# Swiglu experts of a transformer tower: order of the three factors, and how far the gate and up products run in front

### What is the reference?

```python
flat = _rmsnorm(x, ln2_w).reshape(-1, Cx)
probs = jax.nn.softmax(flat @ router_w.T, axis=-1)
tp, ti = jax.lax.top_k(probs, TOPK)                     # TOPK = 2
tp = tp / (jnp.sum(tp, axis=-1, keepdims=True) + 1e-09)
weights = jnp.sum(tp[..., None] * jax.nn.one_hot(ti, NE, dtype=flat.dtype), axis=1)
out = jnp.zeros_like(flat)
for e in range(NE):                                     # NE = 8
    hh = jax.nn.silu(flat @ w1[e].T) * (flat @ w3[e].T)
    out = out + weights[:, e:e + 1] * (hh @ w2[e].T)
return x + out.reshape(Bx, Tx, Cx)
```

### Which lines change?

VectorE now multiplies silu by up first, and this product frees the score buffer; the spread gate comes second, and this product frees the ring buffer. VectorE makes the first product two rounds in front of the second. The gate and up products run four rounds in front instead of two: those of rounds 2 and 3 stand where four unread products stood. ScalarE rounds hidden two rounds behind its silu instead of one, so that the silu of round 1 comes ahead of the rounding of the gates.

```diff
@@ -1265,7 +1265,7 @@
 
                     def gate_and_up(n):
                         if n >= 2:
-                            pe.wait_ge(sem("M_hidden"), n - 1)
+                            pe.wait_ge(sem("M_gated"), n - 1)
                         for w, done in enumerate((sem("M_gate"), sem("M_up"))):
                             up(S[n % 2][:, half(w)], m_lo[:, w, n % NQ, :], m_hi[:, w, n % NQ, :], n // NQ).then_inc(done, 1)
 
@@ -1275,19 +1275,20 @@
                     gate_and_up(1)
                     keep_busy(6)
                     spread_gates("M")
-                    keep_busy(4)
+                    gate_and_up(2)
+                    gate_and_up(3)
                     pe.wait_ge(sem("M_gates_lo"), 2)
                     spread("M", 0, 0, 0)
                     for n in range(2 * NQ + SPLIT):
                         m = n + 1
                         if m < 2 * NQ:
                             if m >= 2:
-                                pe.wait_ge(sem("M_gated"), m - 1)
+                                pe.wait_ge(sem("M_hidden"), m - 1)
                             spread("M", m, m % NQ, m // NQ)
                         if n >= SPLIT:
                             down("M", n - SPLIT, NQ, m_down)
-                        if n + 2 < 2 * NQ:
-                            gate_and_up(n + 2)
+                        if n + 4 < 2 * NQ:
+                            gate_and_up(n + 4)
                     sum_by_token("M")
                     if more:
                         pe.wait_ge(sem("x_loaded"), 16)
@@ -1498,16 +1499,16 @@
                             act.wait_ge(sem(f"{name}_down"), per_half * (j + 1))
                             copy(context_sum[:, half(j)], C[j][D:P, :]).then_inc(sem(f"{name}_sum_copied"), 1)
 
-                    for n in range(2 * NQ + 1):
+                    for n in range(2 * NQ + 2):
                         if n < 2 * NQ:
                             act.wait_ge(sem("M_gate"), n + 1)
                             if n >= 3:
                                 act.wait_ge(sem("M_gated"), n - 2)
                             fn(activated[:, n % 3, :], S[n % 2][:, half(0)], ACT.Silu).then_inc(sem("M_silu"), 1)
-                        if n == 0:
+                        if n == 1:
                             gates_hi("M")
-                        else:
-                            hidden_hi("M", n - 1)
+                        elif n:
+                            hidden_hi("M", n - 2)
                     experts_sum("M", NQ)
                     if more:
                         round_tokens(act, next_tokens)
@@ -1947,19 +1948,27 @@
                     step(v.tensor_scalar(gs[:, 0], gs[:, 0], 1e-9, None, ALU.add))
                     step(v.reciprocal(gs[:, 0], gs[:, 0]))
                     v.tensor_tensor(gates[:], gates[:], e_bcast(gs[:, 0]), ALU.mult).then_inc(sem("M_gates"), 1)
+
+                    def silu_by_up(n):
+
+                        dve.wait_ge(sem("M_silu"), n + 1)
+                        dve.wait_ge(sem("M_up"), n + 1)
+                        if n >= 3:
+                            dve.wait_ge(sem("M_hidden"), n - 2)
+                        v.tensor_tensor(gated[:, n % 3, :], activated[:, n % 3, :], S[n % 2][:, half(1)], ALU.mult)\
+                            .then_inc(sem("M_gated"), 1)
+
+                    silu_by_up(0)
+                    silu_by_up(1)
                     gates_lo("M")
                     for n in range(2 * NQ):
-                        dve.wait_ge(sem("M_silu"), n + 1)
+                        dve.wait_ge(sem("M_gated"), n + 1)
                         dve.wait_ge(sem("M_spread_gate"), n + 1)
-                        if n >= 3:
-                            dve.wait_ge(sem("M_hidden"), n - 2)
-                        v.tensor_tensor(gated[:, n % 3, :], activated[:, n % 3, :], R[n % 2][:], ALU.mult)\
-                            .then_inc(sem("M_gated"), 1)
-                        dve.wait_ge(sem("M_gated"), n + 1)
-                        dve.wait_ge(sem("M_up"), n + 1)
                         hidden_free("M", n)
-                        v.tensor_tensor(hidden[:, n % 3, :], gated[:, n % 3, :], S[n % 2][:, half(1)], ALU.mult)\
+                        v.tensor_tensor(hidden[:, n % 3, :], gated[:, n % 3, :], R[n % 2][:], ALU.mult)\
                             .then_inc(sem("M_hidden"), 1)
+                        if n + 2 < 2 * NQ:
+                            silu_by_up(n + 2)
                     step(v.tensor_tensor(h[:], h[:], f_tok[:], ALU.add))
                     for j in range(2):
                         experts_half("M", j)
```

### What did one profiled run look like?

The page is one execution under the profiler, slowest core; times in us unless marked ns, Lnnn a source line. Parts: engine busy times, 40 slices in busy tenths (PEclk is TensorE's granted clock), DMA queues, the critical chain, the costliest instruction groups (busy, mean ns, idle before and its releaser), DMA issues. The chain is left out here.

```text
span 2061.6 us, 22718 instructions
## 1 busy us (share of the span) xinstructions
PE 1576.3 (76%) x7528; PEld 1148.0 (56%) x7528; DVE 1582.4 (77%) x2716; ACT 1171.6 (57%) x2066; POOL 453.0 (22%) x334
## 2 busy tenths in 40 slices
PE   4579878874879978884687988888387897887077
PEld 2368656633557856651556865664255785665055
DVE  5389776887578977779667988778867897767966
ACT  3147474575636737456474755556655673745647
POOL 5220101500440000331063000060134201024106
PEclk9799888897889979877798997898798997988579
DMA  7340200021032110003005120002202402001000
GB/s 282 111 119 11 93 1 26 21 92 42 6 84 65 35 67 1 26 21 123 11 6 122 31 97 0 26 3 71 73 9 53 99 11 92 1 1 62 0 11 6
DMA packets 33848, 103.57 MB, mean 50 GB/s; under 512 B 9114, under 2 KB 17628, under 8 KB 30253
## 3 DMA queue, kind: packets, MB, share of 16 engines
q1 hardware_dynamic: 32672, 99.07, 15.7%
q10 hardware_dynamic: 1053, 3.01, 0.4%
HBM read 67.27 MB, written 9.31 MB: 37 GB/s over the span
## 5 line engine op out<-in xcount | busy, mean ns | idle before, releaser
L868 DVE TENSOR_TENSOR probsT<-ring,probsT 128x512 fp32r<-128x512 f32 (+3 forms) x512 | 323.2, 637 | 97.0 <-ACT probsT L862 95.9
L862 ACT ACTIVATE probsT<-ring 128x512 fp32r<-128x512 f32 (+3 forms) x512 | 284.5, 558 | 181.5 <-PE ring L835 180.0
L835 PE MATMUL ring<-columns_sb,probs 128*128 128x128 f32 x1856 | 314.0, 287 | 64.7 <-ACT probs L1554 32.3
L835 PEld LDWEIGHTS ring<-columns_sb,probs 128*128 128x128 f32 x1856 | 232.4, 146 | 149.0 <-DVE probsT L868 51.9
L991 POOL TENSOR_TENSOR probsT<-probs,probsT 128x512 fp32r<-128x512 f32 x192 | 250.1, 1303 | 203.8 <-ACT probsT L1385 197.0
L1398 ACT ACTIVATE probs<-scores,nmax 128x1024 f32<-128x1024 f32 (+7 forms) x256 | 236.7, 925 | 59.0 <-DVE nmax L1635 58.8
L1635 DVE TENSOR_REDUCE nmax<-scores 128x1 f32<-128x1024 f32 (+7 forms) x256 | 252.3, 987 | 12.0 <-PE scores L1210 6.3
L513 POOL TENSOR_TENSOR st<-st,exponents 128x8 f32<-128x8 f32 (+2 forms) x36 | 53.9, 1501 | 759.2 <-DVE st L1916 359.6
L850 PE MATMUL context<-probsT,v_pad 128*128 128x512 f32 x448 | 199.8, 446 | 0.0
L1385 ACT ACTIVATE probsT<-probs 128x512 fp32r<-128x512 f32 x224 | 141.5, 632 | 76.4 <-PE context L1255 47.2
L853 PE MATMUL context<-probsT,v_pad 128*128 128x512 f32 x448 | 171.5, 383 | 5.9 <-DVE probsT L868 5.9
(11 more groups left out here) (411 smaller groups left out, 3594.0 us busy)
## 6 DMA issues: line engine op xcount, KB each, us to landing
region<-kept_m_hi SPq DMA_DIRECT2D x4, 2304.0 KB, 11.7
region<-kept_e_hi SPq DMA_DIRECT2D x4, 2048.0 KB, 9.3
region<-kept_m_lo SPq DMA_DIRECT2D x4, 1536.0 KB, 6.6
a_gate<-in_gateT SPq DMA_DIRECT2D x12, 512.0 KB, 3.5
halves<-in_gateT SPq DMA_DIRECT2D x12, 512.0 KB, 4.5
q_late<-q SPq DMA_DIRECT2D x16, 256.0 KB, 4.1
region<-kept_e_lo SPq DMA_DIRECT2D x4, 1024.0 KB, 4.8
region<-region SPq DMA_DIRECT2D x12, 256.0 KB, 4.5
```

The source lines that it names most:

```text
L835: ins = nc.tensor.transpose(R[k % 2][:, chunk(a)], probs[:, x % 2, a, chunk(j)], ident[:])
L862: nc.scalar.activation(probsT[:, 0, m % SPLIT, w:HALF], R[k % 2][:, w:HALF], ACT.Copy)\
L868: nc.vector.tensor_tensor(probsT[:, 1, m % SPLIT, w:HALF], R[k % 2][:, w:HALF], f(probsT[:, 0, m % SPLIT, w:HALF]), ALU.subtract).then_inc ...
```

### How fast was the old version?

| | |
|---|---|
| median of 3 runs | 2067.34 us (2066.61 to 2067.94) |
| the profiled execution | 2063.43 us |
| its span | 2061.6 us |
| granted TensorE clock, mean | 0.859 |
| TensorE matmul busy | 1576.3 us (76%) |
| VectorE busy | 1582.4 us (77%) |
| ScalarE busy | 1171.6 us (57%) |
| GpSimd busy | 453.0 us (22%) |

### What was expected?

TensorE was taken to bound the full Swiglu rounds; 3.2 us gained less 1 us given back leaves some 2.2 us in each of four sequences, about 9 us, so 2058.5 us, from 2054 to 2064.5 us.

### Did it help?

The edit cost 0.91% of the run time.

The changed kernel takes 2086.19 us (median of 4 runs, 2082.26 to 2087.88) against 2067.1 us before; the ratio is 1.0091, with a 95% interval from 1.0076 to 1.0105. It is slower by about 19 us, where the prediction said about 9 us faster. The profiled execution took 2085.0 us, its span is 2083.2 us.

A forecast was written before the change was run, and what follows sets the result against it.

The forecast's parts named there:

- The middle keeps its pace: Full rounds of the Swiglu stage: TensorE is the limit, so seven matmuls still take 1.63 us a round.
- 2.2 us were predicted: Each of the four sequences: some 2.2 us saved on the path to the expert sum, about 9 us in all.
- Silu times up fits into VectorE's idle time before the gates are rounded: Head of the Swiglu stage: products of rounds 0 and 1, 2 x 0.69 us, fit into VectorE's 1.75 us.
- eight matmuls replace the unread ones: Head of the Swiglu stage: matmuls of rounds 2 and 3 run where four unread matmuls (1.18 us) stood.
- TensorE's wait for a score buffer behind the first spreads: Head of the Swiglu stage: a wait like the 1.33 us stays, since round 4 needs the product of round 2.
- The last gate and up products start 3.2 us earlier: Late in each sequence: 131 instead of 145 matmuls come ahead, 14 x 0.23 = 3.2 us earlier.
- About 1 us goes back at the end: End of each stage: VectorE sets the pace; one more product (0.69 us) and some GpSimd time cost 1 us.
- The rival for a slower kernel: Swiglu rounds: clock stays near 0.64 for 14 us, costing 5 us a sequence, about 2078 us; chance of slower 0.05.

### Why was the prediction wrong?

The kernel became about 19 us slower (2086.19 against 2067.1 us), where about 9 us faster were predicted, because the new order closes a ring of waits through ScalarE's queue that takes 3.88 us for two rounds, 1.94 us a round, where seven matmuls need 1.63 us. Before the change the same way spanned three rounds and did not bind. Rounding of hidden waits for the down product three rounds before; the next silu stands behind it on ScalarE; silu times up waits for silu; the gate and up products, now four rounds in front, wait for silu times up; and the spread and the next down product stand behind them on TensorE. None of these waits is long, and no engine in the ring is full: in 6 us of mid stage TensorE is busy 5.31 us instead of 6.00. The four Swiglu stages grew by 17.6 us together, most of the loss (17.6 of the 21.6 us between the two traces).

That the ring is the cause is shown from three sides. With a fourth buffer for the high part and every engine's order unchanged, a round took 1.63 us and the kernel 2061.62 us. With the rounding moved one more round behind silu, TensorE's order unchanged, a round took 1.64 us and the kernel 2059.48 us; both beat the kernel before, which took 2064.29 us on the same chip. With the rounding one round nearer to silu, the ring closed within one round, which took 3.88 us, and the kernel took 2284.43 us, in one run.

Point by point:

- The middle keeps its pace, since no work is added to a round. This is the step that failed. The work of a round is indeed the same, but busy time bounds a round only from below; the order of the waits set it to 1.94 us. ScalarE was left out of the argument altogether, though the diff moved its rounding from one to two rounds behind silu. With the middle back at 1.63 us a round by the fourth buffer, the four stages took 181.65 us instead of 187.95 us before: 1.6 us less a sequence, where 2.2 us were predicted.
- Silu times up fits into VectorE's idle time before the gates are rounded, and eight matmuls replace the unread ones. Right: VectorE's wait there fell from 1.75 to 0.56 us, and the products of round 2 start at 352.72 us, ahead of the rounding of the gates at 353.62 us.
- TensorE's wait for a score buffer behind the first spreads, 1.33 us before, stays. Right: 1.22 us.
- The last gate and up products start 3.2 us earlier. Counted from the rounding of the gates they start 1.37 us later in the first stage (38.91 instead of 37.54 us), because of the ring. With the ring opened by the fourth buffer they start 34.03 us after it, 3.5 us earlier; so the count of matmuls was sound.
- About 1 us goes back at the end, for one more product and some GpSimd time behind the last gate and up products. Too small, a second term that missed. With the ring opened by the fourth buffer, the stage takes 11.37 to 11.43 us from the start of these products to the end of the addition of the expert sum, instead of 8.93 to 9.64 us: 2.2 us more on average. Of this 1.2 us lie ahead of the end of the last hidden and 1.0 us behind it. In the changed kernel itself it is 12.07 to 12.58 us, 7.06 to 7.55 instead of 6.10 to 6.81 us of it behind the last hidden.
- The rival for a slower kernel was the clock. It played no part in the loss: in the rounds of the first stage, from 354 to 391 us, the granted clock is 1.00 before and after. It named the right side with the wrong mechanism.

### What carries over to other kernels?

When products are moved further in front, follow every wait around to where it started and divide the sum of the links by the number of rounds that the ring spans; a ring that spans one round less can bind while every engine has time left. An in-order queue is a link of such a ring: what stands behind a waiting instruction waits with it, whether it depends on it or not (here each silu, behind a rounding that waited 0.61 to 1.04 us). If such a ring binds, another buffer at one link, or one round more between two neighbours on a queue, opens it, as the fourth buffer (1.63 us a round) and the rounding one round later (1.64 us) did here. Three rounds in front instead of four opened it too, and gave the shortest stages.

### What was not expected of the hardware?

On ScalarE the silu of a later round, with its gate product long there (in one round it ended at 385.49 us, silu started at 387.29 us), did not start until the rounding ahead of it had waited its 0.61 to 1.04 us (2.77 us with the rounding one round nearer). The Trainium skill says in PSUM — Partial Sum Buffer, section Engine vs sequencer instructions, that the queues of ScalarE, VectorE and GpSimd are strictly first in, first out; the traces agree, with these waits.

With the rounding one round nearer to silu, TensorE ran three rounds of 3.88 us with matmuls 0.23 us apart, the full clock, waiting 1.99 us in each for silu times up. Then the granted clock fell to 0.66 in a stretch of 9 us in which TensorE was busy 5.03 us; in one round of 5.34 us, matmuls started 0.43 us apart. In this one run the ring of waits cost the clock as well, and the loss grew beyond the ring's own sum.
